# Attention scores from two float32r parts in paired row halves, maxima over two banks

## The diff under test

Queries and keys are split into two parts of type float32r, and a score is three products over 48 rows (50 with the two rows of the shift). Even heads lie in partitions 0 to 49, odd heads in 64 to 113, and the products of an even and an odd head are issued one behind the other, each into its own bank. A maximum chunk is such a pair (26 per group instead of 51), and VectorE reduces its two banks with one instruction; the ring is two pairs of banks. The tail of the keys is taken as the last 66 columns. The cuts into parts lose the middle part; the stored parts are four bytes wide.

```diff
-TERMS = 6
+TERMS = 3
 SHIFT = TERMS * HD
-QROWS = SHIFT + 3
-
-K_PART = [2, 1, 0, 1, 0, 0]
-Q_RUNS = [3, 2, 1]
+QROWS = SHIFT + 2
+HALF = 64
+
+K_PART = [0, 1, 0]
...
-CHUNKS = [([i], r) for i in range(TILES) for r in range(MAIN)]
-CHUNKS += [(list(range(a, b)), MAIN) for a, b in ((0, 6), (6, 11), (11, TILES))]
+TAIL = 66
+PAIRS = GH // 2
+CHUNKS = [([(p, t)], r) for p in range(PAIRS) for t in range(QT) for r in range(MAIN)]
+CHUNKS += [([(p, t) for t in range(QT)], MAIN) for p in range(PAIRS)]
 NCH = len(CHUNKS)
-EARLY = 24
+EARLY = 12
 SOON = 7
-MXR, SCR = 4, 3
+MXR, EXR, SCR = 2, 4, 3
...
         sem = lambda name: ctx.enter_context(nc.semaphore(name))
 
         x_sb = sb("x_sb", [P, TOK, D])
+        with nc.sbuf_tensor("KS", [P, HEADS // 2, NK], F32) as KS:
+            pass
         KSf = sb("KSf", [P, HEADS * NK // 2])
-        KS = KSf[:, :].bitcast(BF16).rearrange("p (h n) -> p h n", h=HEADS)
-        QS = sb("QS", [P, NG, GH, QB], BF16)
+        KR = KS[:, :, :].bitcast(F32R)
+        with nc.sbuf_tensor("QS", [P, NG, PAIRS, QB], F32) as QS:
+            pass
+        QSf = sb("QSf", [P, NG * GH * QB], BF16)
+        QR = QS[:, :, :, :].bitcast(F32R)
...
-        q_scr = nc.dram_tensor("q_scr", [HEADS, 3, HD, NQ], BF16, kind="Internal").ap()
-        k_scr = nc.dram_tensor("k_scr", [3, HEADS, HD, NK], BF16, kind="Internal").ap()
-        m_scr = nc.dram_tensor("m_scr", [3, GH * QB], BF16, kind="Internal").ap()
+        q_scr = nc.dram_tensor("q_scr", [HEADS, 2, HD, NQ], F32, kind="Internal").ap()
+        k_scr = nc.dram_tensor("k_scr", [2, HEADS, HD, NK], F32, kind="Internal").ap()
+        m_scr = nc.dram_tensor("m_scr", [2, GH * QB], F32, kind="Internal").ap()
...
             def load_k(g):
                 for t in range(TERMS):
-                    sp.dma_start(KS[HD * t:HD * t + HD, GH * g:GH * g + GH, :],
-                                 k_scr[K_PART[t], GH * g:GH * g + GH].rearrange("h d n -> d h n")).then_inc(k_in[g], 16)
+                    for e in range(2):
+                        r0 = HALF * e + HD * t
+                        sp.dma_start(KS[r0:r0 + HD, PAIRS * g:PAIRS * g + PAIRS, :],
+                                     k_scr[K_PART[t], GH * g:GH * g + GH].rearrange("(p e) d n -> e d p n", e=2)[e]).then_inc(k_in[g], 16)
 
             def load_q(b, g):
                 r0 = 0
                 for n in Q_RUNS:
-                    sp.dma_start(QS[r0:r0 + HD * n, g, :, :],
-                                 q_scr[GH * g:GH * g + GH, 0:n, :, bass.ds(b * QB, QB)].rearrange("h s d n -> (s d) h n")).then_inc(q_in[g], 16)
+                    for e in range(2):
+                        sp.dma_start(QS[HALF * e + r0:HALF * e + r0 + HD * n, g, :, :],
+                                     q_scr[GH * g:GH * g + GH, 0:n, :, bass.ds(b * QB, QB)].rearrange("(p e) s d n -> e (s d) p n", e=2)[e]).then_inc(q_in[g], 16)
                     r0 += HD * n
 
...
-            def low_part(i):
-                w = width(PARTED[i])
-                s = i % PSLOTS
-                pool.wait_ge(mid_cast, i + 1)
-                pool.tensor_tensor(parts[:, s, 2, 0:w], pres[:, s, 0:w], parts[:, s, 1, 0:w], ALU.subtract).then_inc(parts_done, 1)
-
             for i in range(HOST, len(PARTED)):
                 w = width(PARTED[i])
                 s = i % PSLOTS
                 pool.wait_ge(evac, at[PARTED[i]] + 1)
-                pool.tensor_tensor(pres[:, s, 0:w], pf[:, s, 0:w], parts[:, s, 0, 0:w], ALU.subtract).then_inc(res_done, 1)
-                if i > HOST:
-                    low_part(i - 1)
-            low_part(len(PARTED) - 1)
+                pool.tensor_tensor(parts[:, s, 1, 0:w], parts[:, s, 1, 0:w], parts[:, s, 0, 0:w], ALU.subtract).then_inc(parts_done, 1)
+
             def w_views(w):
                 if w < 2:
                     return w_f, wint[:, w, :, :], IT
...
-            def middle(k):
-                w = width(PARTED[k])
-                s = k % PSLOTS
-                act.wait_ge(res_done, k + 1)
-                act.activation(parts[:, s, 1, 0:w], pres[:, s, 0:w], ACT.Identity).then_inc(mid_cast, 1)
-
             act.wait_ge(consts, 3)
...
-                    act.activation(parts[:, s, 0, 0:w], src[:, 0:w], ACT.Identity, bias=bias)
-                    act.activation(pf[:, s, 0:w], src[:, 0:w], ACT.Identity, bias=bias).then_inc(evac, 1)
-                    if k > HOST:
-                        middle(k - 1)
-                    if k == len(PARTED) - 1:
-                        middle(k)
+                    act.activation(parts[:, s, 0, 0:w].bitcast(F32R), src[:, 0:w], ACT.Identity, bias=bias)
+                    act.activation(parts[:, s, 1, 0:w], src[:, 0:w], ACT.Identity, bias=bias).then_inc(evac, 1)
...
-                bank = 4 + (NCH * g + c) % MXR
-                w = 512 if r < MAIN else NK - TAIL0
-                for k, i in enumerate(tiles):
-                    j, t = i // QT, i % QT
-                    mm = pe.matmul(PS[:, bank, k * w:k * w + w], QS[0:SHIFT, g, j, P * t:P * t + P], KS[0:SHIFT, GH * g + j, 512 * r:512 * r + w],
-                                   start=True, stop=True)
+                bank = 4 + 2 * (c % MXR)
+                n0, w = (512 * r, 512) if r < MAIN else (NK - TAIL, TAIL)
+                for k, (p, t) in enumerate(tiles):
+                    for e in range(2):
+                        r0 = HALF * e
+                        mm = pe.matmul(PS[:, bank + e, k * w:k * w + w], QR[r0:r0 + SHIFT, g, p, P * t:P * t + P],
+                                       KR[r0:r0 + SHIFT, PAIRS * g + p, n0:n0 + w], start=True, stop=True)
                 mm.then_inc(mx_scores, 1)
 
...
+                r0, p = HALF * (j % 2), j // 2
                 i = GH * kt + j
                 if not (isinstance(n, int) and n == 0 and i < SCR):
                     pe.wait_ge(exp_done, 4 * KT * n + i + 1 - score_back(g, i))
-                pe.matmul(PS[0:r, score_bank(g, i), :], KS[0:QROWS, GH * g + j, P * kt:P * kt + r], QS[0:QROWS, g, j, :],
+                pe.matmul(PS[0:r, score_bank(g, i), :], KR[r0:r0 + QROWS, PAIRS * g + p, P * kt:P * kt + r], QR[r0:r0 + QROWS, g, p, :],
                           start=True, stop=True).then_inc(scores, 1)
 
             def pv(b, g, kt):
...
-                for j in range(GH):
+                for p in range(PAIRS):
                     if kt is not None:
-                        qk(b, g, kt, j)
+                        qk(b, g, kt, 2 * p)
+                        qk(b, g, kt, 2 * p + 1)
                     if chunks:
                         max_chunk(*chunks.pop(0))
-                    if j == 1 and pvs is not None:
+                    if p == 0 and pvs is not None:
...
-            def cut(i, step):
-
-                if not 0 <= i < HOST:
-                    return
+            def cut(i):
+
                 w = width(PARTED[i])
                 s = i % PSLOTS
-                if step == 0:
-                    dve.wait_ge(evac, at[PARTED[i]] + 1)
-                    if i >= PSLOTS:
-                        dve.wait_ge(parts_done, i - PSLOTS + 1)
-                    dve.tensor_tensor(pres[:, s, 0:w], pf[:, s, 0:w], parts[:, s, 0, 0:w], ALU.subtract).then_inc(res_done, 1)
-                elif step == 1:
-                    dve.wait_ge(res_done, i + 1)
-                    dve.tensor_copy(parts[:, s, 1, 0:w], pres[:, s, 0:w]).then_inc(mid_cast, 1)
-                else:
-                    dve.wait_ge(mid_cast, i + 1)
-                    dve.tensor_tensor(parts[:, s, 2, 0:w], pres[:, s, 0:w], parts[:, s, 1, 0:w], ALU.subtract).then_inc(parts_done, 1)
+                dve.wait_ge(evac, at[PARTED[i]] + 1)
+                dve.tensor_tensor(parts[:, s, 1, 0:w], parts[:, s, 1, 0:w], parts[:, s, 0, 0:w], ALU.subtract).then_inc(parts_done, 1)
 
             stats_of(0)
             normalise(0)
-            for i in range(HOST + 1):
-
-                cut(i, 0)
-                cut(i - 1, 2)
-                cut(i, 1)
+            for i in range(HOST):
+                cut(i)
...
-                bank = PS[:, 4 + (NCH * g + c) % MXR, :]
+                bank = 4 + 2 * (c % MXR)
                 dve.wait_ge(mx_scores, NCH * n + c + 1)
-                i, w = tiles[0], NK - TAIL0
-                src = bank if r < MAIN else bank[:, 0:len(tiles) * w].rearrange("p (i k) -> p i k", k=w)
-                dve.tensor_reduce(mx[:, g % 2, i:i + len(tiles), r], src, AX.X, ALU.max).then_inc(mx_reduced, 1)
+                p, t = tiles[0]
+                top = mx[:, g % 2, :, r].rearrange("q (p e t) -> q p e t", p=PAIRS, e=2)
+                if r < MAIN:
+                    dve.tensor_reduce(top[:, p, :, t], PS[:, bank:bank + 2, :], AX.X, ALU.max).then_inc(mx_reduced, 1)
+                else:
+                    src = PS[:, bank:bank + 2, 0:QT * TAIL].rearrange("q e (t k) -> q e t k", k=TAIL)
+                    dve.tensor_reduce(top[:, p, :, :], src, AX.X, ALU.max).then_inc(mx_reduced, 1)
...
```

(98 more changed lines are left out.)

## What the kernel has to compute

```python
q = layernorm(x) @ Wq.T + bq        # 2048 x 256
k = context @ Wk.T + bk             # 1601 x 256, context 1601 x 192
v = context @ Wv.T + bv
attn = softmax(einsum('bihd,bjhd->bhij', q, k) * 0.25)
x = x + tanh(g_xattn) * (einsum('bhij,bjhd->bihd', attn, v) @ Wo.T + bo)
x = x + tanh(g_ffn) * ffn(layernorm(x))      # 256 -> 704 -> 256
```

## The kernel as it stood

| what | value |
|---|---|
| median of 3 runs (lowest, highest) | 779.93 us (779.53, 782.71) |
| profiled execution: span | 778.6 us |
| busy of the span: PE, DVE, ACT, POOL | 739.5 (95%), 657.4 (84%), 520.9 (67%), 114.5 us (15%) |
| mean granted TensorE clock | 0.976 of full |
| 200 to 600 us: busy PE, DVE, ACT | 392.7, 356.2, 289.1 us |
| 200 to 600 us: VectorE's reductions of one bank (48 per group) | 509, 10.6 groups |
| chain that ended last | PE 84%, DVE 5%, DMA 4% |

### Profiler output for the unedited kernel

One profiled execution on the slowest core, in us unless ns is written; L12 is line 12 of the kernel. 1 busy time (PEld: TensorE's weight loads), 2 busy tenths in 40 slices (PEclk: granted clock), 3 DMA queues, 4 the chain that ended last, 5 costly groups with the idle time before them and its releaser, 6 DMA issues.

```text
span 778.6 us, 14646 instructions
## 1 busy us (share of the span) xinstructions
PE 739.5 (95%) x4321; PEld 286.4 (37%) x4324; DVE 657.4 (84%) x1256; ACT 520.9 (67%) x982; POOL 114.5 (15%) x126
## 2 busy tenths in 40 slices
PE   6769899999999899999989999999999999999986
PEld 5734533232332232333322332323233323438463
DVE  2759979999998799999987999999999998769768
ACT  2335377777777577777766777777777777774962
POOL 3035840000000000000000000000000003300735
PEclk8979999999999999999998999999999999999998
DMA  9693393000001000000000000000000000100003
GB/s 241 146 146 103 117 136 61 21 18 13 23 1 25 11 23 1 23 8 23 1 26 8 23 1 23 8 24 2 25 5 1 3 8 2 38 2 1 0 1 109
DMA packets 27591, 28.23 MB, mean 36 GB/s; under 512 B 7476, under 2 KB 24629, under 8 KB 27506
## 3 DMA queue, kind: packets, MB, share of 16 engines
q1 hardware_dynamic: 26434, 24.82, 14.7%
q0 software_dynamic: 560, 2.16, 1.0%
q10 hardware_dynamic: 512, 0.20, 0.2%
HBM read 18.21 MB, written 7.90 MB: 34 GB/s over the span
## 4 chain that ended last, share of the span: by engine, by line
PE 84%; DVE 5%; DMA 4%; issue 3%; ACT 3%; SPq 0%; POOL 0%; ACTq 0%; DVEq 0%
PE PS L750 27%; PE PS L739 26%; PE PS L726 22%; DVE mx L981 2%; PE PS L807 1%; DMA big<-in_ctxT 1%; PE PS L706 1%; PE PS L693 1%; DMA k_scr<-probs 1%; DMA KSf<-k_scr 1%; ACT V L643 1%; ACT probs L594 1%; PE PS L894 1%; ACT V L645 1%; PE PS L699 1%
## 5 line engine op out<-in xcount | busy, mean ns | idle before, releaser
L981 DVE TENSOR_REDUCE mx<-PS 128x1 f32<-128x512 f32 (+2 forms) x816 | 497.1, 672 | 67.6 <-PE PS L726 65.0
L594 ACT ACTIVATE probs<-PS 128x512 f32<-128x512 f32 (+1 forms) x832 | 431.0, 601 | 151.8 <-PE PS L739 151.7
L739 PE MATMUL PS<-QS,KSf 99*128 99x512 bf16 (+1 forms) x832 | 311.6, 384 | 8.6 <-issue 5.7
L726 PE MATMUL PS<-KSf,QS 96*128 96x512 bf16 (+1 forms) x1024 | 304.8, 336 | 13.2 <-DMA KSf<-k_scr 10.0
L750 PE MATMUL PS<-probs,V 128*32 128x512 f32 (+1 forms) x1664 | 223.3, 609 | 0.0
L739 PEld LDWEIGHTS PS<-QS,KSf 99*128 99x128 bf16 (+1 forms) x832 | 81.0, 99 | 260.7 <-ACT probs L594 189.3
L726 PEld LDWEIGHTS PS<-KSf,QS 96*128 96x128 bf16 x1024 | 88.7, 98 | 94.4 <-DVE mx L981 18.5
L493 POOL TENSOR_TENSOR big<-U,R 128x512 f32<-128x512 f32 (+1 forms) x15 | 19.1, 1276 | 516.1 <-DVE R L1112 516.1
L750 PEld LDWEIGHTS PS<-probs,V 128*32 128x32 f32 (+1 forms) x1664 | 32.8, 108 | 77.1 <-ACT probs L594 68.3
L706 PE MATMUL PS<-ident 128*128 128x128 f32 x320 | 39.1, 287 | 1.8 <-POOL ident L417 1.8
L706 PEld LDWEIGHTS PS<-ident 128*128 128x128 f32 x320 | 38.7, 203 | 2.6 <-POOL ident L417 1.8
(11 more groups left out here) (146 smaller groups left out, 401.3 us busy)
## 6 DMA issues: line engine op xcount, KB each, us to landing
KSf<-k_scr SPq DMA_DIRECT2D x24, 200.1 KB, 11.1
q_scr<-probs SPq DMA_DIRECT2D x24, 128.0 KB
QS<-q_scr SPq DMA_DIRECT2D x16, 192.0 KB, 3.0
x_sb<-in_x SPq DMA_DIRECT2D x4, 512.0 KB, 11.1
QS<-q_scr SPq DMA_DIRECT2D x16, 128.0 KB, 3.0
out<-xn SPq DMA_DIRECT2D x16, 128.0 KB, 1.7
k_scr<-probs SPq DMA_DIRECT2D x6, 300.0 KB
big<-in_ctxT SPq DMA_DIRECT2D x2, 600.4 KB, 9.0
```

The costliest lines, as they stand in the source:

```text
L594: act.activation(probs[0:r, (KT * g + kt) % PRING, j, :], PS[0:r, score_bank(g, GH * kt + j), :], ACT.Exp, scale=SCALE).then_inc(exp_done, 1)
L726: mm = pe.matmul(PS[:, bank, k * w:k * w + w], QS[0:SHIFT, g, j, P * t:P * t + P], KS[0:SHIFT, GH * g + j, 512 * r:512 * r + w], start=Tru ...
L739: pe.matmul(PS[0:r, score_bank(g, i), :], KS[0:QROWS, GH * g + j, P * kt:P * kt + r], QS[0:QROWS, g, j, :], start=True, stop=True).then_in ...
L981: dve.tensor_reduce(mx[:, g % 2, i:i + len(tiles), r], src, AX.X, ALU.max).then_inc(mx_reduced, 1)
```

## Expected

VectorE was to bound the long middle, all three engines close: 33.5 us per group, 4.3 less, over 16 groups 69 us, plus perhaps 3 us at the start; 780 - 72 = 708 us, predicted as 710, range 682 to 768.

## On the chip

Run time went up by 9.0%.

The changed kernel takes 1.090 times as long as before (95% interval 1.086 to 1.094): 849.17 and 851.53 us against a median of 781.32 us. The profile is of the one at 851.53 us (span 849.7 us, mean granted clock 0.887; before 778.6 us and 0.976).

A forecast was written before the change was run, and what follows sets the result against it.

The forecast's parts named there:

- ways to the other side: Cases in which the array in the long middle stays slow or gets slower; slower had a chance of 0.08.
- float32r at the cost of full float32: Score products in the long middle: pairs of 1.0 us, step 5.1 us, group 66 us, whole about 1,230 us; slower 0.08.
- two passes: Milder case for float32r score products: array left at 2.8 us a step, time near 775 us; no chance of its own.
- halves that don't overlap: Milder case for the paired heads: array left at 2.8 us a step, time near 775 us; no chance of its own.
- A float32r product streams once, halves overlap: Score products in the long middle: a pair needs about 0.25 us instead of 0.44, a step of the array 2.06 us.
- VectorE then bounds, 33.5 us per group: Long middle: VectorE busy 30.7 us per group, with waits 33.5, 4.3 less; over 16 groups 69 us.
- the small rings of banks: Long middle: engines wait through two pairs of maximum banks and three score banks, so 33.5 us per group against 30.7 busy.
- Two banks at once save 2.5 us per group: VectorE's maxima: two banks at once about 1.13 us against two at 0.618, 24 pairs saving about 2.5 us per group.
- 3 us gained at the start: Cutting the parts at the start: fewer steps give perhaps 3 us more, a guess.

## Afterwards

### Why the prediction was wrong

The forecast was 710 us, a gain of 70 us; measured were 849 to 852 us, a loss of 68 to 70. Two steps of the prediction failed. One turned the gain into nothing, the other made the loss.

**The main cause of the loss: the clock, which the prediction held constant.** It took its step from rows at full clock and had no term for the clock; nor was a lower clock among its ways to the other side, which were float32r at the cost of full float32, two passes, or halves that don't overlap. TensorE's granted clock falls to half (1.2 GHz) at the first two turns of the loop over blocks of 512 queries, where the engine idles for 2.4 to 3.4 us before and after the change, and after it also at the start of the main loop. With products of 96 and 99 rows it came back within 10 us; with 48 and 50 rows it stayed at half for some 65, 72 and 14 us, with TensorE busy nearly all the time. A step (128 keys of a group of four heads: four score products, some four maximum products and the value products) takes 4.5 us there against 2.85, so these 150 us at half clock cost an estimated 150 x (1 - 2.85 / 4.5) = 55 us. The proof: with 64 rows instead of 48 and 50, order and waits of the steps alike, the clock recovers within 4 us and the time is 793.06 us instead of 849 to 852. That is 56 to 58 of the 68 to 70 us lost: 8 of them before the main loop, and in it, from the first shifted score product to the last group's result, 608.3 us instead of 659.0. The opposite test agrees: the kernel before, with its products cut to the first 48 and 50 of their rows, runs at half clock from 125 to 1,150 us and takes 1,265.8 us. It leaves out the larger products of parts, so its values differ as well; with 64 rows in the changed kernel the scores are whole.

**"A float32r product streams once, halves overlap": right.** A pair held the array for 0.23 us at full clock, and for 0.34 us right behind the value products; 0.25 was assumed. The Trainium skill's page "TensorE: Matmul & The Clock Gate", in its part on packing small matmuls, says that products in different row groups run at the same time; the trace agrees with that 0.23 us.

**"VectorE then bounds, 33.5 us per group": wrong, and the reason why there was no gain.** The prediction added up what each engine has to do, and let the small rings of banks cost some 3 us; it did not follow the order of waits. With two heads back to back and three score banks, the second product of a step's first pair needs the bank of the third score of the step before, so that score's exponential must be done. The loop is: value products 1.00 us, third score to the start of its exponential 0.54, the exponential until the waiting product starts 0.65, that product and the maximum pair 0.66; in all 2.85 us, what the step took before (2.84). So at full clock nothing was gained: from one group's result to the next it is 37.5 us after the change and 36.7 before, and the 608.3 us of the main loop with 64 rows, at nearly full clock throughout, stand against 599.6 before. Moving the value products into that wait, between the two heads, made the step 2.61 us, the group 34.7 us at full clock and the whole kernel 768.35 us, 1.5% faster than before; halving the columns of the exponentials made the step 2.63 us. With the value products moved, VectorE is busy for some 31.8 of the 34.7 us per group (114.62 of 125 us at full clock): only then does it come close to being the bound.

**"Two banks at once save 2.5 us per group": too large.** The cost of 1,024 elements was extrapolated from the lengths of single instructions, which overlap, and set against engine time per instruction. Measured were 1.195 us of engine time against 1.236 for two single ones, 24 x 0.04 = 1 us per group.

**"3 us gained at the start": wrong.** The first shifted score product (keys on partitions) starts at 113.0 us, 101.5 before. Here too the clock is part: with 64 rows it starts at 105.0 us. What the other 3.5 us are was not taken apart.

**What stays open.** The rows are not all. With the value products between the two heads the clock recovers in 3 to 10 us although the products still have 48 and 50 rows, and with half the columns of the exponentials the mean granted clock is 0.898 to 0.961 instead of 0.789 to 0.887. Both shorten the wait; in the first the odd head's product also runs beside the maximum products. What decides was not isolated. Adding one product of 128 rows per step, identity against identity, did not help (854 to 974 us); whether its zeros are to blame was not tested either.

### What to carry to other kernels

Fewer rows did not shorten a product here (0.40 us long with 48 rows, 0.39 with 64), and they cost the clock: look at the granted clock by windows, and at how fast it returns after a pause, before and after any change that thins out the array. Widening the products to 64 rows, mostly with zeros of the queries, left the step at 2.85 us and was worth 56 us; try it, and a different order of the products, when a clock does not come back. And when two operations are grouped, follow the release of their buffers in order: a sum of engine times finds no loop that goes through a wait.

### What the runs showed of the hardware that was not expected

- TensorE at half clock for 1,025 us without a break while busy 1,024.22 us of them, with products of 48 and 50 rows and 128 columns of weights. The Trainium skill's page "TensorE: Matmul & The Clock Gate", in its part on the clock gate, ties the clock to how busy the engine has been; by the busy time that the profile counts, the trace does not agree: with 64 rows in the changed kernel TensorE ran at full clock while busy for 133.08 of 145 us.
- How long the clock stays down varies from one execution to the next: 849.17 to 921.56 us for one and the same kernel, with mean granted clocks from 0.886 to 0.789, where the kernel with 64 rows kept within 792.64 to 796.85 us.
- A float32r pair of 512 columns in two row halves takes the array about as long as one bfloat16 product: 0.23 us until the next product starts, against starts 0.22 us apart for single bfloat16 products.
